# First pair of cross attention: layer-norm statistics ahead of the zero fills, fills moved back, an own transfer for the second pair, values ahead of score estimates

## The chip, the cores and the metric

The kernel runs on one core of a Trainium2 chip. The metric is device microseconds (us) of one execution of the whole program, taken as the median of several runs. TensorE (PE in the profile) multiplies matrices into PSUM, VectorE (DVE), ScalarE (ACT) and GpSimd (POOL) do the elementwise work, and SyncE (SP) issues the transfers. The engines run at the same time, each in its own program order, and wait for each other on semaphores.

## The reference

`x` has 16 sequences of 128 rows and 256 columns, and `ctx_1024` gives each of them a context of the same shape. All of it is fp32. The part around the change is the first line, cross attention of 16 heads of width 16. The second line is two layers of rotary local attention and gated feed-forward, which the change doesn't touch.

```python
x = x + xattn(layernorm(x), ctx, ctx)      # Q = LN(x) Wq.T + bq; K, V from ctx; softmax(Q K.T / 4) V; Wo, bo
x = x + ffn_block(layernorm(x))            # two layers: local attention with window 128, then gelu-gated FFN
```

## The kernel before

The 16 sequences go through cross attention in 8 pairs, in a software pipeline that is written out by hand. Each engine has a function `x_step(p)`, run for p = -1, 0, 1, ... 8 (pairs 2 to 5 in a loop). In step p, pair p ("here") gets its scores, exponentials and weighted values, pair p + 1 ("head") gets its layer norm output transposed and its Q, K and V made, and pair p - 1 ("tail") is normalised and added to x. A step has two halves, b = 0 and b = 1. Step -1 has a head only (pair 0), and so it shows the whole latency of one pair, with nothing to fill TensorE.

What pair 0 passes through, with the lines of the profile:

- SP (L406 to L418) issues on one queue, in this order: x of pair 0, `consts` (identity and two mask columns), the cross attention weights `wx`, the context of pair 0, eight small tensors that all count on `vectors_loaded` (biases, selectors, rotary tables), x of all other pairs in one transfer (`x_rest_loaded`), the context of pair 1, and 2 MB of attention weights into `stage`.
- DVE's prologue casts the identity to bf16 (L1077), zeroes two value tiles `V_pad` (L1085) and a small tile `x_nm` (L1086, `fills_made`), casts the causal mask (L1077), then does pair 0's statistics in `ln_stats` (L1096 and L1100), waits for POOL's 1/sqrt in `ln_power` (L1467 and L1469), and writes the normalised pair `z_sb` in `ln_apply` (L1107). Then it waits for all eight vectors, multiplies the rotary tables (L1176) and makes the masked query bias `bq_sb` (L1179), on which ACT's copy of Q waits.
- POOL fills the causal mask, serves `ln_power` for pair 0, then zeroes eight tiles `qm_hi`/`qm_lo` of the later self attention (L1491), and enters `x_step(-1)`: `ln_power` for pair 1, then the bf16 copies `QM_bf` (L1510) and `K_bf` (L1512) of pair 0. Only step 0 waits for the 2 MB of attention weights, adds the output bias and splits a piece of those weights (L1502, L1472, L1474).
- PE transposes `z_sb` (L472) and the context (L479), makes Q and K (L486, `project_q`, `project_k`), in half b = 1 makes an estimate of the scores in bf16 (L521, `x_guess`), from which DVE takes row maxima (L1133, `x_max`), and then V (L505, `project_v`). Step 0 begins with the exact scores (L532) less the maximum (L537), on which ACT's exponential `x_E` (L862) waits.

PE waits for everything of the prologue ahead of its first transpose:

```python
pe.wait_ge(g.consts_loaded, 16)
pe.wait_ge(g.ident_bf_made, 1)
pe.wait_ge(g.fills_made, 1)
```

Of the kernel before, what the change touches and what calls it, by code (L numbers as in the profile page):

```python
# [7 lines left out]
B, S, D = 16, 128, 256  # L8
# [51 lines left out]
class Signals:  # L60


    def __init__(self, sem):

        self.consts_loaded = sem("consts_loaded")
        self.x_first_loaded = sem("x_first_loaded")
        self.x_rest_loaded = sem("x_rest_loaded")
# [4 lines left out]
        self.ctx1_loaded = sem("ctx1_loaded")  # L72
        self.vectors_loaded = sem("vectors_loaded")
# [135 lines left out]
def program(nc, x, ctx, wx, bx, bv, bo, watt, scales, rot, wffn, lng, b1, consts, select, out):  # L209
# [195 lines left out]
    def _(sp):  # L405
# [4 lines left out]
        for dst, src in ((bx_sb[:, :, :], bx), (bv_sb[:, :], bv.partition_broadcast(P)), (select_sb[:, :], select),  # L410
# [5 lines left out]
        sp.dma_start(x_all[:, 2:B, :], x_dram[:, 2:B, :]).then_inc(g.x_rest_loaded, 16)  # L416
        sp.dma_start(ctx_sb[1][:, :, :], ctx_dram[:, 2:4, :]).then_inc(g.ctx1_loaded, 16)
# [29 lines left out]
    def _(pe):  # L447
# [139 lines left out]
        def x_step(p):  # L587
# [5 lines left out]
            for b in range(2):  # L593
# [15 lines left out]
                if here and b == 1:  # L609
                    x_weighted(p, 0)  # L610
# [4 lines left out]
                if heads and b == 1:  # L615
                    x_guess(head, 0)
# [3 lines left out]
                if heads and b == 1:  # L620
                    project_v(head)
                if here and b == 1:
                    x_weighted(p, 1)
# [451 lines left out]
    def _(dve):  # L1075
# [6 lines left out]
        dve.wait_ge(g.consts_loaded, 16)  # L1082
        copy(ident_bf[:, :], ident).then_inc(g.ident_bf_made, 1)
        for i in range(2):
            last = nc.vector.memset(V_pad[i][:, :, :, :, :], 0.0).then_inc((g.y_ffn_ready, g.ffn_out_ready)[i], FIRST)  # L1085
        nc.vector.memset(x_nm[0][:, :], 0.0).then_inc(g.fills_made, 1)  # L1086
        dve.wait_ge(g.causal_made, 2)
        copy(causal[:, :, :], causal32[:, :, :]).then_inc(g.causal_made, 1)

        def ln_stats(h):  # L1090

            if h.j is None and h.c < 2:
                dve.wait_ge((g.x_first_loaded, g.x_rest_loaded)[h.c], 16)
# [78 lines left out]
        ln_stats(Step(0))  # L1172
        ln_apply(Step(0))
        dve.wait_ge(g.vectors_loaded, 8 * 16)
        for l in range(DEPTH):
            last = nc.vector.tensor_tensor(rot_scaled[:, l, :, :, :], rot_scaled[:, l, :, :, :], rot_tab[:, :, :, :], ALU.mult)  # L1176
        last.then_inc(g.rot_scaled_made, 1)
# [4 lines left out]
        def x_step(p):  # L1182
# [3 lines left out]
            for b in range(2):  # L1186
# [26 lines left out]
                if (head + 1).within(1, PAIRS) and b == 1:  # L1213
                    ln_apply(head + 1)
                if final and b == 1:
# [481 lines left out]
```

## Time and profile before

| | us |
|---|---|
| time, median of 3 runs (lowest to highest) | 816.59 (814.41 to 818.35) |
| the profiled execution: its time; its span | 818.16; 816.4 |
| granted TensorE clock, mean of the profiled execution | 0.982 of full |
| TensorE busy | 743.0 (91%) |
| VectorE, ScalarE, GpSimd busy | 607.0, 446.3, 461.7 |
| TensorE busy in the first 13 us | 0.03 |
| bytes moved by DMA; of them in the first 24 us | 19.85 MB; about 6 MB |

The page of the profile gives busy times over the whole span. Those say little about a change at the start of the program. The rows further down are from the timeline (start, duration, engine, line, operation, and in brackets the idle time of the engine before it with what ended it), from tables by window (busy time of each engine in a stretch, granted clock, DMA share), and from the list of transfers (time from issue to landing). A time t in the timeline is us from the span's start.

### The profile page before, as it was taken

What the parts mean: (1) busy time and instruction counts of PE and PEld (TensorE: products, weight loads), DVE (VectorE), ACT (ScalarE), POOL (GpSimd) and SP (SyncE); (2) the same over time, 40 slices, a digit from 0 to 9 for tenths busy, and PEclk for the clock granted to TensorE, in tenths of its full rate; (3) what the DMA queues carried; (4) which work ended last, traced back from release to release, by engine and by line L of the source; (5) the groups of instructions that cost most, each with busy time, mean ns of one, the idle gap of its engine ahead of it and who ended that gap; (6) DMA issues with size and microseconds to landing.
All of it is one profiled execution on the core that took longest, in us unless ns stands there. A gap on an engine that the chain in (4) does not pass through costs nothing. (4 is left out here: it accounts for less than half of the span.)

```text
span 816.4 us, 18474 instructions
## 1 busy us (share of the span) xinstructions
PE 743.0 (91%) x6448; PEld 613.7 (75%) x6448; DVE 607.0 (74%) x1281; ACT 446.3 (55%) x896; POOL 461.7 (57%) x532
## 2 busy tenths in 40 slices
PE   3799999877999999997899998899999998799998
PEld 2678887665877777786688886677778787588887
DVE  4456767557899999998555746899999999566543
ACT  2333443325777777776344533776776776443332
POOL 2323443238898989993034425898898997022030
PEclk9899999999999999999999999999999999999999
DMA  8100000110000000000300020000000000000000
GB/s 302 63 16 16 14 13 0 56 56 1 5 5 6 6 3 6 7 5 7 109 1 0 0 110 1 1 7 5 6 4 5 6 5 7 8 17 13 26 26 26
DMA packets 12592, 19.85 MB, mean 24 GB/s; under 512 B 928, under 2 KB 11648, under 8 KB 11904
## 3 DMA queue, kind: packets, MB, share of 16 engines
q1 hardware_dynamic: 12544, 19.21, 6.8%
q8 instruction: 30, 0.49, 0.3%
q14 instruction: 18, 0.15, 0.1%
HBM read 15.03 MB, written 2.10 MB: 21 GB/s over the span
## 5 line engine op out<-in xcount | busy, mean ns | idle before, releaser
L1527 POOL TENSOR_TENSOR rnorm<-ss,neg_half 128x8 f32<-128x8 f32 x64 | 106.9, 1670 | 6.2 <-POOL ss L1524 1.8
L450 PE MATMUL bank<-att_hi,hT_hi 128*128 128x512 f32 x188 | 82.8, 441 | 6.4 <-DVE hT_lo L1080 6.2
L1534 POOL TENSOR_TENSOR qk<-qk_a,qk_b 128x512 f32<-128x512 f32 x60 | 76.9, 1281 | 0.0
L928 ACT ACTIVATE squares<-bank 128x512 f32<-128x512 f32 x62 | 37.0, 597 | 72.6 <-PE bank L452 71.1
L862 ACT ACTIVATE x_E<-bank_set 128x1024 f32<-128x1024 f32 x32 | 31.0, 1021 | 80.8 <-PE bank_set L537 80.8
L452 PE MATMUL bank<-att_hi,hT_lo 128*128 128x512 f32 x188 | 74.9, 399 | 0.0
L451 PE MATMUL bank<-att_lo,hT_hi 128*128 128x512 f32 x188 | 74.6, 397 | 0.0
L1133 DVE TENSOR_REDUCE x_nm<-bank_set 128x8 bf16<-128x1024 f32 x32 | 37.7, 1219 | 43.4 <-PE bank_set L521 43.4
L1540 POOL TENSOR_TENSOR qk<-qk,rnorm 128x512 f32<-128x512 f32 x64 | 66.7, 1043 | 2.9
L1467 POOL TENSOR_SCALAR rstd<-mv 128x2 f32<-128x2 f32 x16 | 3.1, 192 | 105.2 <-DVE mv L1100 56.9
L1080 DVE TENSOR_TENSOR qm_lo<-bank,qm_hi 64x256 fp32r<-64x256 f32 x128 | 53.6, 419 | 11.3 <-ACT k_hi L857 10.4
L1545 POOL TENSOR_SCALAR_AFFINE_SELECT E<-E 128x512 f32<-128x512 f32 x64 | 41.1, 642 | 25.9 <-ACT E L953 25.9
L857 ACT ACTIVATE p<-E 128x512 f16<-128x512 f32 x64 | 40.3, 630 | 28.1 <-POOL E L1545 28.1
L1577 POOL TENSOR_SCALAR rstd<-mv 128x4 f32<-128x4 f32 x8 | 1.6, 194 | 92.9 <-DVE mv L1360 92.9
L457 PE MATMUL bank_set<-qm_hi,k_hi 128*128 128x256 f32 x128 | 41.7, 326 | 13.0 <-issue 7.7
L1029 ACT ACTIVATE gel<-bank,b_sb 128x512 f32<-128x512 f32 x24 | 16.5, 689 | 65.7 <-PE bank L452 65.7
L1524 POOL TENSOR_SCALAR ss<-ss 128x8 f32<-128x8 f32 x64 | 25.1, 393 | 47.4 <-DVE ss L1250 44.4
L1080 DVE TENSOR_TENSOR p<-E,p 128x512 f16<-128x512 f32 x64 | 51.2, 800 | 0.3 <-ACT p L857 0.3
L1250 DVE TENSOR_REDUCE ss<-squares 128x8 f32<-128x512 f32 x64 | 43.5, 680 | 10.1 <-ACT squares L928 9.9
L450 PEld LDWEIGHTS bank<-att_hi,hT_hi 128*128 128x128 f32 x188 | 36.0, 191 | 19.3 <-DVE hT_lo L1080 9.0
L857 ACT ACTIVATE qm_hi<-bank 64x256 fp32r<-64x256 f32 x128 | 47.5, 371 | 3.5 <-PE bank L667 1.6
L450 PE MATMUL bank_set<-ffn_hi,u_hi 128*128 128x256 f32 x160 | 48.4, 303 | 0.7 <-DVE u_lo L1080 0.7
(174 smaller groups left out, 2627.7 us busy)
## 6 DMA issues: line engine op xcount, KB each, us to landing
stage<-in_wffn SPq DMA_DIRECT2D x2, 2176.0 KB, 8.5
stage<-in_watt SPq DMA_DIRECT2D x2, 2048.0 KB, 10.9
ctx_sb<-in_ctx SPq DMA_DIRECT2D x8, 256.0 KB, 2.7
out<-y_all SPq DMA_DIRECT2D x8, 256.0 KB, 2.1
y_shift<-y_all SPq DMA_DIRECT2D x32, 63.5 KB
x_all<-in_x SPq DMA_DIRECT2D x1, 1792.0 KB, 11.2
wx_sb<-in_wx SPq DMA_DIRECT2D x1, 1024.0 KB, 6.0
select_sb<-in_select SPq DMA_DIRECT2D x1, 384.0 KB, 6.6
```

The costliest lines, as they stand in the source:

```text
L450: nc.tensor.matmul(out_ap, l_hi, r_hi, start=first, stop=False)
L451: nc.tensor.matmul(out_ap, l_hi, r_lo, start=False, stop=False)
L452: return nc.tensor.matmul(out_ap, l_lo, r_hi, start=False, stop=last)
L457: nc.tensor.matmul(out_ap, k_h, q_h, start=True, stop=False)
L857: return nc.scalar.activation(o, i, ACT.Copy)
L1080: return nc.vector.tensor_tensor(o, a, b, ALU.subtract)
L1133: nc.vector.tensor_reduce(x_nm[q % 2][:, :].rearrange("p (i n) -> p i n", i=2), bank_set[q % 2][:, :, :].rearrange("p i (n t) -> p i n t", ...
L1250: nc.vector.tensor_reduce(ss[:, n, :], squares[:, n, :].rearrange("p (h d) -> p h d", h=H), AX.X, ALU.add).then_inc(g.sums_done, 1)
L1527: nc.gpsimd.tensor_tensor(rnorm[:, n, :], ss[:, n, :], neg_half[:, 0:H], ALU.pow).then_inc(g.rnorm_ready, 1)
L1534: nc.gpsimd.tensor_tensor(qk[a.slot][:, n, :], qk_a[:, n, :], qk_b[:, n, :], ALU.add).then_inc(g.qk_sum, 1)
L1540: nc.gpsimd.tensor_tensor(v, v, broadcast(rnorm[:, n, :].unsqueeze(2), [P, H, HD]), ALU.mult).then_inc(g.qk_ready, 1)
L1545: nc.gpsimd.affine_select(out=E[h][:, :, :], in_=E[h][:, :, :], compare_op=ALU.is_ge, fill=0.0, base=0, pattern=[[0, 4], [1, P]], channel_ ...
```

## The change

Five edits, all about the start of the program, up to pair 0's exponential:

1. DVE's prologue begins with `ln_stats` of pair 0. The identity cast and the zeroing of `V_pad[0]` come behind it, and the zeroing of `V_pad[1]` and `x_nm` and the cast of the causal mask come behind `ln_apply`. The rotary product, with its wait for all vectors, moves to the end of DVE's step -1. The query bias waits only for the first two vectors, which have a semaphore of their own (`biases_loaded`).
2. POOL's eight zero fills of `qm_hi`/`qm_lo` move behind `x_step(-1)`.
3. In POOL's step -1 the `ln_power` of pair 1 moves behind the two bf16 copies of pair 0.
4. x of pair 1 and its context are two transfers of 256 KB each, ahead of the six remaining vectors. The rest of x follows with 12 sequences in place of 14.
5. In PE's step -1 `project_v` comes ahead of `x_guess`.

PE and POOL get a wait for the six vectors in step 0, where they first read them.

```diff
-        for dst, src in ((bx_sb[:, :, :], bx), (bv_sb[:, :], bv.partition_broadcast(P)), (select_sb[:, :], select),
+        sp.dma_start(bx_sb[:, :, :], bx).then_inc(g.biases_loaded, 16)
+        sp.dma_start(bv_sb[:, :], bv.partition_broadcast(P)).then_inc(g.biases_loaded, 16)
+        sp.dma_start(x_all[:, 2:4, :], x_dram[:, 2:4, :]).then_inc(g.x_second_loaded, 16)
+        sp.dma_start(ctx_sb[1][:, :, :], ctx_dram[:, 2:4, :]).then_inc(g.ctx1_loaded, 16)
+        for dst, src in ((select_sb[:, :], select),
...
-        sp.dma_start(x_all[:, 2:B, :], x_dram[:, 2:B, :]).then_inc(g.x_rest_loaded, 16)
-        sp.dma_start(ctx_sb[1][:, :, :], ctx_dram[:, 2:4, :]).then_inc(g.ctx1_loaded, 16)
+        sp.dma_start(x_all[:, 4:B, :], x_dram[:, 4:B, :]).then_inc(g.x_rest_loaded, 16)
...
                 if here and b == 1:
+                    if p.j is None and p.c == 0:
+                        pe.wait_ge(g.vectors_loaded, 6 * 16)
                     x_weighted(p, 0)
...
-                if heads and b == 1:
+                first = p.j is None and p.c == -1
+                if heads and b == 1 and not first:
                     x_guess(head, 0)
...
                     project_v(head)
+                if first and b == 1:
+                    x_guess(head, 0)
...
-        dve.wait_ge(g.consts_loaded, 16)
-        copy(ident_bf[:, :], ident).then_inc(g.ident_bf_made, 1)
-        for i in range(2):
-            last = nc.vector.memset(V_pad[i][:, :, :, :, :], 0.0).then_inc((g.y_ffn_ready, g.ffn_out_ready)[i], FIRST)
-        nc.vector.memset(x_nm[0][:, :], 0.0).then_inc(g.fills_made, 1)
-        dve.wait_ge(g.causal_made, 2)
-        copy(causal[:, :, :], causal32[:, :, :]).then_inc(g.causal_made, 1)
...
         ln_stats(Step(0))
+        dve.wait_ge(g.consts_loaded, 16)
+        copy(ident_bf[:, :], ident).then_inc(g.ident_bf_made, 1)
+        nc.vector.memset(V_pad[0][:, :, :, :, :], 0.0).then_inc(g.y_ffn_ready, FIRST)
         ln_apply(Step(0))
-        dve.wait_ge(g.vectors_loaded, 8 * 16)
-        for l in range(DEPTH):
-            last = nc.vector.tensor_tensor(rot_scaled[:, l, :, :, :], rot_scaled[:, l, :, :, :], rot_tab[:, :, :, :], ALU.mult)
-        last.then_inc(g.rot_scaled_made, 1)
+        nc.vector.memset(V_pad[1][:, :, :, :, :], 0.0).then_inc(g.ffn_out_ready, FIRST)
+        nc.vector.memset(x_nm[0][:, :], 0.0).then_inc(g.fills_made, 1)
+        dve.wait_ge(g.causal_made, 2)
+        copy(causal[:, :, :], causal32[:, :, :]).then_inc(g.causal_made, 1)
+        dve.wait_ge(g.biases_loaded, 2 * 16)
...
+                if p.j is None and p.c == -1 and b == 1:
+                    dve.wait_ge(g.vectors_loaded, 6 * 16)
+                    for l in range(DEPTH):
+                        last = nc.vector.tensor_tensor(rot_scaled[:, l, :, :, :], rot_scaled[:, l, :, :, :], rot_tab[:, :, :, :],
+                                                       ALU.mult)
+                    last.then_inc(g.rot_scaled_made, 1)
...
         ln_power(Step(0), rstd[:, 0:2], mv[:, 0:2, 1:2].squeeze(2), g.var_ready, g.eps_added, g.rstd_ready)
-        for t in (qm_hi, qm_lo):
-            for i in range(2):
-                for h in range(2):
-                    last = nc.gpsimd.memset(f(t[i][h][:, :, :, :]), 0.0)
-        last.then_inc(g.qm_zeros_made, 1)
...
+            if first:
+                ln_power(Step(1), rstd[:, 0:2], mv[:, 0:2, 1:2].squeeze(2), g.var_ready, g.eps_added, g.rstd_ready)
 
         x_step(Step(-1))
+        for t in (qm_hi, qm_lo):
+            for i in range(2):
+                for h in range(2):
+                    last = nc.gpsimd.memset(f(t[i][h][:, :, :, :]), 0.0)
+        last.then_inc(g.qm_zeros_made, 1)
```

VectorE from the start of the program to pair 0's keys, before:

```order
L1077 CAST ident_bf<-const_sb 128x128
L1085 MEMSET V_pad 128x1024 x2
L1086 MEMSET x_nm 128x4
L1077 CAST causal<-causal 128x512
L1096 BN_STATS bn<-x_all 128x6 x2
L1100 BN_AGGR mv<-bn 128x2 x2
L1107 TENSOR_SCALAR z_sb<-x_all,mv,rstd 128x256 x2
L1176 TENSOR_TENSOR rot_scaled<-rot_scaled,rot_tab 128x256 x2
L1179 TENSOR_SCALAR bq_sb<-bx_sb,const_sb 128x2 x2
L1115 TENSOR_SCALAR K<-bank,bx_sb 128x256 x2
```

The same place of VectorE in the changed kernel (its line numbers are its own):

```order
L1098 BN_STATS bn<-x_all 128x6 x2
L1102 BN_AGGR mv<-bn 128x2 x2
L1087 CAST ident_bf<-const_sb 128x128
L1177 MEMSET V_pad 128x1024
L1109 TENSOR_SCALAR z_sb<-x_all,mv,rstd 128x256 x2
L1179 MEMSET V_pad 128x1024
L1180 MEMSET x_nm 128x4
L1087 CAST causal<-causal 128x512
L1185 TENSOR_SCALAR bq_sb<-bx_sb,const_sb 128x2 x2
L1117 TENSOR_SCALAR K<-bank,bx_sb 128x256 x2
```

The statistics moved from behind both fills to the front, one fill stands in the time in which POOL makes 1/sqrt, and the other stands between `z_sb` and the small fill that releases PE.

GpSimd from pair 0's 1/sqrt to its step 0, before:

```order
L1469 TENSOR_TENSOR rstd<-rstd,neg_half 128x2
L1491 MEMSET qm_hi 128x512 x4
L1491 MEMSET qm_lo 128x512 x4
L1467 TENSOR_SCALAR rstd<-mv 128x2
L1469 TENSOR_TENSOR rstd<-rstd,neg_half 128x2
L1510 CAST QM_bf<-QM 128x1024
L1512 CAST K_bf<-K 128x512
L1502 TENSOR_TENSOR x_all<-x_all,bo_sb 128x512
```

And in the changed kernel:

```order
L1481 TENSOR_TENSOR rstd<-rstd,neg_half 128x2
L1520 CAST QM_bf<-QM 128x1024
L1522 CAST K_bf<-K 128x512
L1479 TENSOR_SCALAR rstd<-mv 128x2
L1481 TENSOR_TENSOR rstd<-rstd,neg_half 128x2
L1530 MEMSET qm_hi 128x512 x4
L1530 MEMSET qm_lo 128x512 x4
L1511 TENSOR_TENSOR x_all<-x_all,bo_sb 128x512
```

The eight fills and pair 1's 1/sqrt now stand behind the two casts on which PE's score estimate waits.

## Rows read from the trace of the kernel before

**Rows 1.** Busy time by window, cross attention after its first pair (window, length, busy)

```profile
30.00:130.00 100.00, 98.36 (x1476) 80.55 (x1476) 61.66 (x126) 43.17 (x65) 34.17 (x47) 1.00 0.05 15
```

**Rows 2.** Timeline from the start to PE's first work (start, duration, operation, idle before)

```profile
3.75 0.23 DVE L1077 CAST ident_bf<-const_sb 128x128 bf16<-128x128 f32 x1 [3.75 <-DMA const_sb<-in_consts]
4.14 0.91 DVE L1085 MEMSET V_pad<- 128x1024 f32 x1 [0.16 <-issue]
...
6.38 0.75 DVE L1096 BATCH_NORM_STATS2 bn<-x_all 128x6 f32<-128x256 f32 x2
...
7.17 0.25 DVE L1100 BATCH_NORM_AGGREGATE mv<-bn 128x2 f32<-128x6 f32 x2
...
8.57 1.92 POOL L1491 MEMSET qm_hi<- 128x512 f32 x4
8.65 4.17 DVE L1107 TENSOR_SCALAR z_sb<-x_all,mv,rstd 128x256 f32<-128x256 f32 x2 [1.24 <-POOL rstd L1469]
...
12.97 1.09 PE L472 MATMUL bank<-const_sb,z_sb 128*128 128x128 f32 x4 [12.97 <-DVE z_sb L1107]
```

**Rows 3.** Timeline from pair 0's Q to its exponential

```profile
14.83 2.69 PE L486 MATMUL bank<-zT,wx_sb 128*128 128x256 f32 x8
...
17.35 1.89 PE L486 MATMUL bank<-cT,wx_sb 128*128 128x256 f32 x8
...
19.28 0.88 DVE L1115 TENSOR_SCALAR K<-bank,bx_sb 128x256 f32<-128x256 f32 x2 [4.45 <-PE bank L486]
...
22.13 1.04 POOL L1510 CAST QM_bf<-QM 128x1024 bf16<-128x1024 f32 x1
23.11 0.61 POOL L1512 CAST K_bf<-K 128x512 bf16<-128x512 f32 x1
...
23.87 0.61 PE L521 MATMUL bank_set<-K_bf,QM_bf 32*128 32x128 bf16 x16 [4.63 <-POOL K_bf L1512]
...
24.42 3.78 PE L505 MATMUL bank<-wx_sb,cT 128*128 128x256 f32 x8
24.54 2.36 DVE L1133 TENSOR_REDUCE x_nm<-bank_set 128x8 bf16<-128x1024 f32 x2 [3.43 <-PE bank_set L521]
...
28.13 2.02 PE L532 MATMUL bank_set<-QM,K 32*128 32x256 f32 x16
...
29.04 0.73 DVE L1107 TENSOR_SCALAR z_sb<-x_all,mv,rstd 128x256 f32<-128x256 f32 x2
...
30.74 1.94 ACT L862 ACTIVATE x_E<-bank_set 128x1024 f32<-128x1024 f32 x2 [11.19 <-PE bank_set L537]
```

**Rows 4.** By window, as PE idles and works again: length, busy PE to POOL, granted clock

```profile
20.00:24.00 4.00, 0.13 (x8) 0.16 (x12) 1.07 (x5) 0.00 (x0) 2.45 (x4) 0.89 0.73 295
24.00:28.00 4.00, 4.00 (x24) 2.74 (x18) 2.36 (x2) 0.00 (x0) 3.08 (x3) 0.50 0.01 4
```

**Rows 5.** Timeline, pair 1: exact scores, and the values' projection of the same form

```profile
36.87 1.15 PE L532 MATMUL bank_set<-QM,K 32*128 32x256 f32 x16
...
41.86 1.99 PE L505 MATMUL bank<-wx_sb,cT 128*128 128x256 f32 x8
```

**Rows 6.** Timeline, SP's issue of pair 0's x and context

```profile
0.81 0.44 SPq L406 DMA_DIRECT2D x_all<-in_x  x1
...
2.27 0.43 SPq L409 DMA_DIRECT2D ctx_sb<-in_ctx  x1
```

**Rows 7.** Transfers issued in the first 3 us, KB and us to landing

```profile
x_all<-in_x SPq DMA_DIRECT2D x1, 256.0 KB, 2.7
ctx_sb<-in_ctx SPq DMA_DIRECT2D x1, 256.0 KB, 6.3
```

**Rows 8.** Timeline, first work behind the vectors and behind the attention weights, pair 2's 1/sqrt

```profile
13.80 0.76 DVE L1176 TENSOR_TENSOR rot_scaled<-rot_scaled,rot_tab 128x256 f32<-128x256 f32 x2 [0.98 <-DMA rot_scaled<-in_scales]
...
24.75 1.26 POOL L1502 TENSOR_TENSOR x_all<-x_all,bo_sb 128x512 f32<-128x512 f32 x1 [1.03 <-DMA stage<-in_watt]
...
38.88 0.19 POOL L1467 TENSOR_SCALAR rstd<-mv 128x2 f32<-128x2 f32 x1 [10.97 <-DVE mv L1100]
```

More of the change, by code:

```diff
@@ L66, in __init__ @@
         self.x_first_loaded = sem("x_first_loaded")
+        self.x_second_loaded = sem("x_second_loaded")
         self.x_rest_loaded = sem("x_rest_loaded")
@@ L72, in __init__ @@
         self.ctx1_loaded = sem("ctx1_loaded")
+        self.biases_loaded = sem("biases_loaded")
         self.vectors_loaded = sem("vectors_loaded")
@@ L1080, in sub @@
             return nc.vector.tensor_tensor(o, a, b, ALU.subtract)
-        dve.wait_ge(g.consts_loaded, 16)
-        copy(ident_bf[:, :], ident).then_inc(g.ident_bf_made, 1)
-        for i in range(2):
-            last = nc.vector.memset(V_pad[i][:, :, :, :, :], 0.0).then_inc((g.y_ffn_ready, g.ffn_out_ready)[i], FIRST)
-        nc.vector.memset(x_nm[0][:, :], 0.0).then_inc(g.fills_made, 1)
-        dve.wait_ge(g.causal_made, 2)
-        copy(causal[:, :, :], causal32[:, :, :]).then_inc(g.causal_made, 1)
         def ln_stats(h):
-            if h.j is None and h.c < 2:
-                dve.wait_ge((g.x_first_loaded, g.x_rest_loaded)[h.c], 16)
+            if h.j is None and h.c < 3:
+                dve.wait_ge((g.x_first_loaded, g.x_second_loaded, g.x_rest_loaded)[h.c], 16)
             wait_apart(dve, g.z_ready, h.times(1), g.wait_carried)
@@ L1499, in x_step @@
             if here:
+                if p.j is None and p.c == 0:
+                    pool.wait_ge(g.vectors_loaded, 6 * 16)
                 pool.wait_ge(g.z_ready, p.times(1, 1))
@@ L1503, in x_step @@
                 split_weights(att_hi, att_lo, p.times(WATT // PAIRS), WATT // PAIRS, g.att_w_hi, g.att_w_made, p.times(1, 1))
-            if (head + 1).within(1, PAIRS):
+            first = p.j is None and p.c == -1
+            if (head + 1).within(1, PAIRS) and not first:
                 ln_power(head + 1, rstd[:, 0:2], mv[:, 0:2, 1:2].squeeze(2), g.var_ready, g.eps_added, g.rstd_ready)
```

## The prediction, made before the changed kernel was run

> **What bounds the kernel now.** I read the tables by window first, to see whether time won at the start reaches the end. From 30 us on, TensorE is busy for 98.36 of 100 us in cross attention [rows 1], each of its later stages waits for the stage before and for nothing at a fixed time, and so a shift of the first exponential should move all that follows. The first 30 us are another matter: TensorE does nothing until 12.97 and then waits in turn for one engine after another. There a chain of single operations is the bound, and the timeline is the view to read. A change of 0.5% (about 4.1 us) is what a measurement of this kernel can tell from none.
>
> What the reader is to see in it:
> - DVE starts at 3.75, when the constants have landed, and zeroes two tiles before it looks at x, whose statistics run from 6.38 to 7.42 [rows 2]. But x of pair 0 is issued at 0.81 and takes 2.7 to land, so it is there at 3.5 [rows 6, 7]. That is 2.9 us of avoidable wait.
> - `z_sb`, two operations that take 0.73 elsewhere [rows 3], takes 4.17 here, from 8.65 to 12.82 [rows 2]. It starts 0.08 after POOL's train of eight fills (the row shown and a second one of four, 3.79 us together) and ends after it. VectorE was held for the whole train: 3.44 us lost.
> - After K is kept at 20.16, POOL begins `QM_bf` only at 22.13, since it serves pair 1's 1/sqrt first, and PE idles from 19.24 to 23.87 [rows 3].
> - TensorE's granted clock then falls to 0.50 (1.2 GHz) [rows 4], and V takes 3.78 where the same eight matmuls take 1.99 at full clock (2.4 GHz); the exact scores take 2.02 against 1.15 [rows 3, 5]. V ends at 28.2, after the maxima (26.90), so the slow V is what pair 0's scores wait for.
>
> **The start, to PE's first transpose.** Statistics start at 3.5. Their end is 1.04 later, and from their start to `z_sb` the trace has 2.27 (6.38 to 8.65), so POOL's result is there at 5.8. Meanwhile DVE has the identity cast (from 3.75 to the first fill's end at 5.05 there are 1.30 us of two operations and a gap): 4.6 + 1.3 = 5.9. `z_sb`, now with no POOL work beside it, 6.0 to 6.7. PE still waits for `fills_made`, which costs the second fill (0.16 gap, 0.91) and a small one: 7.85, plus the 0.15 from the last DVE result to PE. PE starts at **8.0** instead of 12.97, a gain of 4.97. The context is issued at 2.27 and lands 6.3 later, 8.6 [rows 6, 7], in time for its transposes behind those of z. The query bias needs two small vectors that were issued just behind it; ACT asks for it only at 12.6. What stands between PE's start and the result can't shrink much further, as the context is nearly as late.
>
> The trace has no row in which a DVE fill runs beside POOL's 1/sqrt. I take no delay, as the nearest row with both engines active that shows none (DVE's maxima at 24.54, 2.36 long, beside POOL's add at 24.75) suggests; the upper bound is a whole fill, 0.9 us, since the train of fills held `z_sb` for all its length. The Trainium skill (SBUF — State Buffer, Who interferes with whom) says that one engine's instruction holds the pair of ports shared by VectorE and GpSimd, and the other blocks fully; it names `tensor_scalar` among those that may need the pair, and lets a DVE instruction with at most one SBUF input outside the 2-port modes go free. For `z_sb` the trace agrees with that rule: 4.17 against 0.73. For the fill the two readings are 0.9 us apart, and that is rival 4.
>
> **From there to the exponential.** From PE's start to K kept the trace has 7.19 (12.97 to 20.16): K kept at 15.2. V, now first, takes 1.99 to 17.25. `K_bf` is no bound: POOL, free of the fills, starts `QM_bf` at 14.6, as soon as ACT has copied Q, and ends both (1.04 and 0.61) at 16.3. The estimate and its way to DVE take 0.67 (23.87 to 24.54, at the slow clock, so an upper bound): 17.9. Maxima 2.36: 20.3, plus 0.1. From exact scores to exponential the trace has 2.61, less 0.87 if the clock is full: 1.74. So `x_E` starts at **22.1** instead of 30.74 [rows 3]: a gain of 8.6.
>
> **Values ahead of estimates** isn't free within that sum. With the clock full, the estimate could run at 16.3, but waits for V until 17.25, and the exact scores come about 1.0 later than the other order would give. It pays only if V would otherwise end behind the maxima, as it did at the slow clock. It does fill PE's idle time: what is left is about 1 us before V and 2.5 before the scores, against 4.6 before.
>
> **The clock at the start** is the largest unknown. Q takes 2.69 and K, the same form, 1.89 [rows 3]: the first few Q matmuls ran slowly though the record says full clock. So TensorE starts slow and becomes fast some 3 us after its first work. Nothing in the trace ties that moment to my new start. The best case is as before (cost 0), the worst is Q and K both at V's slow 3.78: 7.56 against 4.41, cost 3.15. I take 0.6, near the row of this kernel. Were the moment unrelated to my new start, any cost from 0 to 3.15 would be as likely, with a mean of 1.6; that is rival 5. The Trainium skill (TensorE: Matmul & The Clock Gate, Part 1) says so: the monitor's window runs freely and isn't reset by a kernel's start. This trace, one execution, can't show it.
>
> **What is moved and hidden.** POOL's train (3.8) with the 1/sqrt ahead of it would run from 17.4 to 21.2. `z_sb` of pair 1 is ready to run at 21.2 (maxima 20.3, V copies 0.9), so just clear; if it were held a second time, PE needs it only at 22.6, and the next estimate needs both exponentials, at 24. The rotary product (0.76) comes behind it on DVE and delays nothing before 24. It waits for all vectors: before, they were there at 13.80 [rows 8]; the 512 KB now ahead of them cost 1.7 at the 295 GB/s of [rows 4], so they are there at 15.5, six us before DVE asks. PE's and POOL's new waits for them are later still. The two transfers for pair 1 are asked for at 15.2 (x) and 22.6 (context); they stand in the queue between the context of pair 0 (8.6) and the vectors (15.5). All of x stands where it did. POOL's step 0 starts when the 2 MB of weights have landed, at 24.75 before and now [rows 8], and its 3.1 us end at 27.9, while the next result that PE needs of POOL, pair 2's 1/sqrt and the casts behind it, is asked for at 38.88 - 8.6 = 30.3. That work ate into nothing before and has 2.4 us left.
>
> Sum: 8.6 - 0.6 = **8.0 us**. The profiled execution would take 818.16 - 8.0 = 810.2. It lies 1.6 above the median of the runs, 816.59, so I say **808.6**.
>
> **Rivals.**
> 1. The clock stays low or falls again in the gaps (2.5 us before the scores), so that pair 0 runs at half clock throughout. For it: the fall at an idle time of 4.6 us, and the slow start. Against: the gaps of the following pairs leave the clock at 1.00 [rows 1]. Price: Q and K 3.15, V 1.8, scores 0.87, together 5.8 of the 8.6. Gain 2.8, time 813.8, counted as no change. Chance 0.09.
> 2. The gain is won at 22 us and lost later, in a place where the self attention's half-clock stretches fall otherwise. For it: a mean clock of 0.982 over 816.4 us means some 29 us at half clock, of which the first stage has 7, so such stretches exist and may move. Against: the same stages stand in the same order. It would have to cost 4 us or more; time 813 to 816. Chance 0.03.
> 3. **Slower.** The 2 MB of attention weights land late, behind a queue that SP now fills with one more transfer. POOL waits for them in step 0, with pair 2's 1/sqrt and pair 1's casts queued behind, and PE's estimates behind those. It decides from a landing past 24.7 + 2.4 = 27.1 on, and each us beyond is lost. To be slower by 0.5% it must be past 27.1 + 8.0 + 4.1 = 39, time 820.7 or more. Against: the same bytes are asked for, from the same start, and the queue was never empty before 22 us. Chance 0.03 with all other ways to be slower.
> 4. The order does less than it says. `fills_made` keeps PE behind both fills (priced above at 1.1 us), and DVE's first fill holds POOL's 1/sqrt: PE starts at 8.9, the time is 809.5. Chance 0.13.
> 5. The clock rises at a moment of its own: gain 8.6 - 1.6 = 7.0, time 809.6. For and against it there is one execution, in which the slow part was short. Chance 0.12.
>
> **Numbers.** The forecast holds 0.60, and rivals 4 and 5, of the same sign, 0.25. The gain of these three lies between 8.6 - 3.15 - 0.9 = 4.6 and about 9.5 (a shorter way of the estimate, no slow matmuls at all). With 1.5 for the scatter of medians that is 805.6 to 813.5. I give 805.0 to 813.0, which leaves out part of rival 1 and rivals 2 and 3. Chances: faster 0.87 (the forecast, rivals 4 and 5, and a little of 1 and 2), same 0.10, slower 0.03.
>
> **What would show it.** Right: first transpose at 8.0 and `z_sb` of 0.7; K kept near 15.2; no DMA ahead of pair 1's statistics; no window of clock 0.50 before 30; V in 2.0; first exponential at 22 to 23; and the same distance from it to the end as before, 785.7. Wrong: V of 3.8; `z_sb` of pair 1 of several us beside the eight fills; POOL's step 0 starting well past 25; or an end that moved by less than the first exponential did.

## The result, and the profile after

| | kernel before | changed kernel |
|---|---|---|
| median of 13 runs (lowest to highest), us | 816.59 (813.75 to 821.68) | 809.91 (808.34 to 813.95) |
| profiled execution: time; span, us | 818.16; 816.4 | 810.61; 808.9 |
| mean granted clock of it | 0.982 | 0.987 |

The ratio of the changed kernel to the one before is 0.9917, with a 95% interval of 0.9894 to 0.9939. Timed a second time it was 0.9898 (0.9872 to 0.9923), with medians of 809.42 (5 runs) and 816.57 (9 runs). So the change is faster by 0.6 to 1.3%, some 7 us, where 8.0 was forecast, and 808.6 stood against 809.9.

The timeline of the changed kernel, from its start to K of pair 0 kept (start, duration, engine, line, operation, idle before), answers to [rows 2] and the first half of [rows 3]:

```profile
3.66 0.75 DVE L1098 BATCH_NORM_STATS2 bn<-x_all 128x6 f32<-128x256 f32 x2 [3.66 <-DMA x_all<-in_x]
...
4.96 0.91 DVE L1177 MEMSET V_pad<- 128x1024 f32 x1 [0.16 <-issue]
5.18 0.72 POOL L1481 TENSOR_TENSOR rstd<-rstd,neg_half 128x2 f32<-128x2 f32 x1
...
5.93 0.73 DVE L1109 TENSOR_SCALAR z_sb<-x_all,mv,rstd 128x256 f32<-128x256 f32 x2
...
6.83 0.91 DVE L1179 MEMSET V_pad<- 128x1024 f32 x1 [0.16 <-issue]
...
8.02 1.09 PE L477 MATMUL bank<-const_sb,z_sb 128*128 128x128 f32 x4 [8.02 <-DVE x_nm L1180]
...
10.27 1.12 PE L484 MATMUL bank<-const_sb,ctx_sb 128*128 128x128 f32 x4 [1.17 <-DMA ctx_sb<-in_ctx]
...
11.18 3.25 PE L491 MATMUL bank<-zT,wx_sb 128*128 128x256 f32 x8
...
14.27 1.89 PE L491 MATMUL bank<-cT,wx_sb 128*128 128x256 f32 x8
...
16.20 0.88 DVE L1117 TENSOR_SCALAR K<-bank,bx_sb 128x256 f32<-128x256 f32 x2 [4.95 <-PE bank L491]
```

The statistics run at 3.66 instead of 6.38, right behind their transfer. `z_sb` takes 0.73 instead of 4.17. POOL's 1/sqrt (5.18 to 5.90) runs beside DVE's fill (4.96 to 5.87), and neither is longer than alone. PE starts at 8.02; the forecast was 8.0. Then comes a wait that the forecast didn't have: the context's transposes start at 10.27, 1.17 us of idle PE, released by a transfer.

From there to pair 0's exponential, for the second half of [rows 3] and for [rows 8]:

```profile
17.13 1.99 PE L510 MATMUL bank<-wx_sb,cT 128*128 128x256 f32 x8 [0.97 <-DVE K L1117]
...
19.06 0.40 PE L526 MATMUL bank_set<-K_bf,QM_bf 32*128 32x128 bf16 x16
...
19.51 2.36 DVE L1135 TENSOR_REDUCE x_nm<-bank_set 128x8 bf16<-128x1024 f32 x2 [1.50 <-PE bank_set L526]
...
21.92 1.15 PE L537 MATMUL bank_set<-QM,K 32*128 32x256 f32 x16 [2.46 <-DVE x_nm L1135]
22.57 0.82 DVE L1109 TENSOR_SCALAR z_sb<-x_all,mv,rstd 128x256 f32<-128x256 f32 x2
...
23.66 1.94 ACT L872 ACTIVATE x_E<-bank_set 128x1024 f32<-128x1024 f32 x2 [7.19 <-PE bank_set L542]
...
24.41 1.27 POOL L1511 TENSOR_TENSOR x_all<-x_all,bo_sb 128x512 f32<-128x512 f32 x1 [1.48 <-DMA stage<-in_watt]
```

V takes 1.99 where it took 3.78, the exact scores 1.15 where they took 2.02. The exponential starts at 23.66 instead of 30.74, 7.1 us earlier. POOL's step 0 starts at 24.41, where it started at 24.75 before, and costs nothing. Against [rows 4], the clock stays at full in the window in which PE waits for the maxima (length, busy PE, PEld, DVE, ACT, POOL, granted clock, DMA share, GB/s):

```profile
20.00:24.00 4.00, 2.08 (x33) 1.73 (x34) 4.00 (x10) 0.34 (x1) 2.93 (x7) 1.00 0.82 336
```

In the 100 us behind, the counterpart of [rows 1] has PE busy for the same 98.36:

```profile
22.50:122.50 100.00, 98.36 (x1470) 80.28 (x1466) 63.21 (x131) 43.17 (x65) 37.27 (x50) 1.00 0.06 18
```

The last exponential of cross attention starts at 157.9 instead of 165.0, again 7.1 earlier, and the span ends 7.5 earlier. What is won at the start arrives at the end.

### The profile page after: what moved, and what is told of

Read it like the earlier page. It is cut to its first block and busy times, and to the rows that moved or that the text cites. A ratio compares the mean times of both kernels' runs of the same rounds, so it can differ in the third digit from the quotient of the medians.

```text
span 808.9 us, 18444 instructions
## 1 busy us (share of the span) xinstructions
PE 738.8 (91%) x6416; PEld 612.2 (76%) x6448; DVE 602.1 (74%) x1281; ACT 446.3 (55%) x896; POOL 461.4 (57%) x532
```

## The experiments

The start is a chain of single operations, so the profile of one execution times each link to hundredths, while the whole time scatters by several us. In all runs the readings are therefore the links of the chain: PE's start, the start of Q, the end of K, the start of pair 0's exponential. A ratio with an interval rests on several runs; where only one run was timed, its time is called single, to be held against the 807.96 to 813.95 of the changed kernel's runs. Where an edit is said to be made, all else is the changed kernel, but for one run that starts from the kernel before.

### POOL's fills back in their old place

```diff
         ln_power(Step(0), rstd[:, 0:2], mv[:, 0:2, 1:2].squeeze(2), g.var_ready, g.eps_added, g.rstd_ready)
+        for t in (qm_hi, qm_lo):
+            for i in range(2):
+                for h in range(2):
+                    last = nc.gpsimd.memset(f(t[i][h][:, :, :, :]), 0.0)
+        last.then_inc(g.qm_zeros_made, 1)
...
         x_step(Step(-1))
-        for t in (qm_hi, qm_lo):
...
```

> The changed kernel with one edit undone: POOL's eight zero fills stand again behind pair 0's 1/sqrt. Theory (a train of POOL fills holds the first z_sb to its end): the train runs from 5.9 to 9.7, z_sb ends near 10.1 instead of 6.7, and V_pad's second fill follows, so PE starts at 11.4 instead of 8.0. The 1.2 us that PE then waited for the context are absorbed, so the first exponential is 2.2 us later than the changed kernel's 23.66, at 25.9, and the time about 2 us longer (ratio to before 0.994). Rival (z_sb was slow because DVE's own operations or the DMA load held it): z_sb takes 0.7 to 1 us, PE starts at 8.0 and the exponential at 23.7.

Ratio to before 0.9958 (0.9938 to 0.9977), median 814.47 of 10 runs. Its timeline, and its window from 20 to 24:

```profile
5.99 2.20 POOL L1503 MEMSET qm_hi<- 128x512 f32 x4
...
6.07 1.66 DVE L1109 TENSOR_SCALAR z_sb<-x_all,mv,rstd 128x256 f32<-128x256 f32 x2
...
8.14 2.20 POOL L1503 MEMSET qm_lo<- 128x512 f32 x4
...
8.73 0.67 DVE L1087 CAST causal<-causal 128x512 bf16<-128x512 f32 x1
...
10.95 3.75 PE L491 MATMUL bank<-zT,wx_sb 128*128 128x256 f32 x8
...
14.49 2.30 PE L491 MATMUL bank<-cT,wx_sb 128*128 128x256 f32 x8
...
22.56 2.09 PE L537 MATMUL bank_set<-QM,K 32*128 32x256 f32 x16 [2.46 <-DVE x_nm L1135]
...
25.65 1.94 ACT L872 ACTIVATE x_E<-bank_set 128x1024 f32<-128x1024 f32 x2 [8.91 <-PE bank_set L542]
```

```profile
20.00:24.00 4.00, 1.54 (x21) 1.22 (x16) 3.85 (x9) 0.00 (x0) 0.00 (x0) 0.77 0.81 334
```

`z_sb` was slow, as the theory said, but took 1.66 and not 4.2: its two operations (1.05 and 0.69) got in between POOL's fills, of which the third and the fourth took 0.66 each instead of 0.52. Of the second four, the two beside VectorE's fill took 0.52, and one beside the cast of the causal mask 0.79; the cast itself took 0.67 instead of 0.42. That the train holds `z_sb` to its end is what one trace shows, not a rule. PE started 1.1 later, at 9.08, and the context was there in time, so Q started at 10.95, no later than in the changed kernel. The exponential came 2.0 later all the same, at 25.65, which is the number that was expected, for another reason: Q and K ran slowly for longer (5.84 from Q's start to K's end, against 4.98), and the clock fell (0.52 from 22 to 25), in the same idle time of 2.46 us in which it stayed up in the changed kernel. Over all its runs this undoing costs about 4 us, more than its one profile explains at the start; the later stages of that execution were slower too, with 654.9 from the last exponential to the end against 651.0, at a mean clock of 0.979.

### VectorE's prologue in the old order

```diff
-        ln_stats(Step(0))
         dve.wait_ge(g.consts_loaded, 16)
         copy(ident_bf[:, :], ident).then_inc(g.ident_bf_made, 1)
         nc.vector.memset(V_pad[0][:, :, :, :, :], 0.0).then_inc(g.y_ffn_ready, FIRST)
-        ln_apply(Step(0))
         nc.vector.memset(V_pad[1][:, :, :, :, :], 0.0).then_inc(g.ffn_out_ready, FIRST)
         nc.vector.memset(x_nm[0][:, :], 0.0).then_inc(g.fills_made, 1)
         dve.wait_ge(g.causal_made, 2)
         copy(causal[:, :, :], causal32[:, :, :]).then_inc(g.causal_made, 1)
+        ln_stats(Step(0))
+        ln_apply(Step(0))
```

> The changed kernel with VectorE's prologue in the old order (identity, both V_pad fills, x_nm, causal mask, then statistics and z_sb of pair 0), all else as changed. Theory (the context's landing at 10.2 is now what Q waits for): z_sb ends at 9.4, PE starts at 9.55, the context's transposes at 10.6 instead of 10.27, and the first exponential is only 0.3 to 0.4 us later than 23.66, so the statistics' move earns little of the gain by itself. Rival (the prologue's order earns what the forecast gave it): PE's start is 1.5 later and the exponential is 1.5 later too, at 25.2.

```profile
9.76 1.09 PE L477 MATMUL bank<-const_sb,z_sb 128*128 128x128 f32 x4 [9.76 <-DVE z_sb L1109]
...
11.63 2.78 PE L491 MATMUL bank<-zT,wx_sb 128*128 128x256 f32 x8
...
23.63 1.94 ACT L872 ACTIVATE x_E<-bank_set 128x1024 f32<-128x1024 f32 x2 [7.19 <-PE bank_set L542]
```

PE started at 9.76, 1.74 later than with the statistics ahead, and Q at 11.63, only 0.45 later than in the changed kernel's first profile, where the context was late. But in two other profiles with the statistics ahead the context was there at once and Q started at 9.8 and 9.9. So the edit is worth 0.45 to 1.8 us at Q's start, as the context lands: the theory holds beside the changed kernel's first profile, and the rival beside those in which the context was early. That the exponential came at 23.63 is chance: Q and K took 4.50 in that execution. The single time was 811.44.

### The estimate ahead of the values

```diff
-                if heads and b == 1 and not first:
+                if heads and b == 1:
                     x_guess(head, 0)
...
-                if first and b == 1:
-                    x_guess(head, 0)
```

> The changed kernel with the estimate ahead of the values again on PE. Theory (at full clock V ahead of the estimate costs): the estimate runs at 18.2 instead of 19.06, the maxima start 0.85 earlier, V hides under them, and the first exponential comes at 22.8 instead of 23.66. Rival (V first keeps TensorE's clock up): in the idle time before the estimate, 2.1 us from 16.2, the granted clock falls, a window shows 0.50, V takes 3.8 and the exponential comes at 24 or later.

```profile
14.12 0.88 DVE L1114 TENSOR_SCALAR K<-bank,bx_sb 128x256 f32<-128x256 f32 x2 [3.80 <-PE bank L491]
...
16.20 0.40 PE L526 MATMUL bank_set<-K_bf,QM_bf 32*128 32x128 bf16 x16 [2.12 <-POOL K_bf L1519]
...
18.93 1.94 POOL L1527 MEMSET qm_lo<- 128x512 f32 x4
...
19.72 1.61 DVE L1106 TENSOR_SCALAR z_sb<-x_all,mv,rstd 128x256 f32<-128x256 f32 x2
...
20.80 1.94 ACT L869 ACTIVATE x_E<-bank_set 128x1024 f32<-128x1024 f32 x2 [6.41 <-PE bank_set L542]
...
21.39 0.66 PE L477 MATMUL bank<-const_sb,z_sb 128*128 128x128 f32 x4 [0.18 <-DVE z_sb L1106]
```

From the start of keeping K (14.12) to the exponential it took 6.68. In the changed kernel it was 7.46 (16.20 to 23.66), and 7.46 again in its two repeats. So V ahead of the estimate costs 0.78 us in the chain. The rival fell: PE idled 2.12 before the estimate and no window showed a lower clock. Nor did one in any of the three later versions with this order. The new thing is in `z_sb` of pair 1: it met POOL's moved fills, took 1.61, and PE waited 0.18 for it. The exponential at 20.80 owes 2.1 of its 2.9 us over the changed kernel's first profile to a context that was in time and to a short Q (2.56), which are luck, and 0.78 to the order. The single time was 807.91.

### Pair 1's 1/sqrt ahead of the casts

```diff
-            if (head + 1).within(1, PAIRS) and not first:
+            if (head + 1).within(1, PAIRS):
                 ln_power(head + 1, ...)
...
-            if first:
-                ln_power(Step(1), ...)
```

> The changed kernel with pair 1's 1/sqrt ahead of pair 0's two casts again on POOL. Theory (the casts are what the estimate waits for as soon as they end behind V): from K kept, statistics of pair 1 take 1.0, POOL's two operations 1.2, the casts 1.6, so the estimate starts 3.9 after K kept instead of 1.9 to 2.0, and the exponential 8.5 after K kept instead of 6.6. PE idles 1.9 us before the estimate and 2.5 before the scores. Rival (POOL has slack there): 6.6 again.

```profile
16.23 0.88 DVE L1117 TENSOR_SCALAR K<-bank,bx_sb 128x256 f32<-128x256 f32 x2 [4.30 <-PE bank L491]
...
20.82 0.41 PE L526 MATMUL bank_set<-K_bf,QM_bf 32*128 32x128 bf16 x16 [1.67 <-POOL K_bf L1522]
...
23.68 2.09 PE L537 MATMUL bank_set<-QM,K 32*128 32x256 f32 x16 [2.46 <-DVE x_nm L1135]
...
26.77 1.94 ACT L872 ACTIVATE x_E<-bank_set 128x1024 f32<-128x1024 f32 x2 [10.57 <-PE bank_set L542]
```

The estimate started 4.6 behind the start of keeping K (the changed kernel: 2.86), 1.7 us later, as expected to 0.2. The clock fell as well (0.73 in the window 21 to 22, 0.50 from 24 to 28), the exact scores took 2.09 instead of 1.15, and the exponential came 10.5 behind, not 8.5 + 0.9. The single time was 814.95. So this edit, one line moved behind two, carries 1.7 us of chain. That it also keeps the clock up is not shown, since the clock fell in the run with the fills back too, where the idle times were those of the changed kernel. What the two runs have in common is that Q and K were slow longest in them, 5.65 and 5.84, against 4.50 to 5.18 in the five traces with V first in which the clock stayed up. Whether that has to do with the fall is open.

### Pair 1's transfers behind the vectors, or none of their own

```diff
-        sp.dma_start(x_all[:, 2:4, :], x_dram[:, 2:4, :]).then_inc(g.x_second_loaded, 16)
-        sp.dma_start(ctx_sb[1][:, :, :], ctx_dram[:, 2:4, :]).then_inc(g.ctx1_loaded, 16)
         for dst, src in ((select_sb[:, :], select),
...
+        sp.dma_start(x_all[:, 2:4, :], x_dram[:, 2:4, :]).then_inc(g.x_second_loaded, 16)
+        sp.dma_start(ctx_sb[1][:, :, :], ctx_dram[:, 2:4, :]).then_inc(g.ctx1_loaded, 16)
         sp.dma_start(x_all[:, 4:B, :], x_dram[:, 4:B, :]).then_inc(g.x_rest_loaded, 16)
```

> The changed kernel with the two new transfers of pair 1 (x and context) behind the six vectors instead of ahead of them. Theory (they share the queue's bandwidth with pair 0's context and delay it from 8.6 to 10.2): the context lands near 8.6 to 8.9, PE doesn't wait before its transposes, and the first exponential comes 1.2 us earlier than 23.66, at 22.4 to 22.6 if the slow part of Q is as long; pair 1's x is there by 16 and delays nothing. Rival (the context is late for another reason, the slowness of that execution's transfers): it lands at 10.2 again and nothing moves.

The list of transfers issued in the first 3 us (KB, us from issue to landing), of the changed kernel and then of this one:

```profile
ctx_sb<-in_ctx SPq DMA_DIRECT2D x1, 256.0 KB, 8.0
```

```profile
ctx_sb<-in_ctx SPq DMA_DIRECT2D x1, 256.0 KB, 7.0
```

The exponential came at 22.62, and the ratio was 0.9888 (0.9858 to 0.9917), which overlaps both ratios of the changed kernel. I took the 8.0 at first for the price of the two transfers. But the changed order gave 6.4 to 8.0 in eight traces (8.0, 6.8, 6.7, 6.4, 7.3, 7.6, 6.4, 6.8), and with no or later own transfers it was 6.2 to 7.0 in four (6.3, 7.0, 6.2, 6.6). The means differ by 0.5, and the ranges overlap. Whether the two transfers delay pair 0's context is open; that its landing varies by 1.6 us from run to run is shown.

The other variant has x of 14 sequences in one transfer again, behind the vectors:

```diff
-        sp.dma_start(x_all[:, 2:4, :], x_dram[:, 2:4, :]).then_inc(g.x_second_loaded, 16)
...
-        sp.dma_start(x_all[:, 4:B, :], x_dram[:, 4:B, :]).then_inc(g.x_rest_loaded, 16)
+        sp.dma_start(x_all[:, 2:B, :], x_dram[:, 2:B, :]).then_inc(g.x_rest_loaded, 16)
+        sp.dma_start(ctx_sb[1][:, :, :], ctx_dram[:, 2:4, :]).then_inc(g.ctx1_loaded, 16)
```

> The changed kernel without the own transfer of pair 1's x (x of 14 sequences and then pair 1's context, both behind the six vectors as in the kernel before). Theory (the large transfer lands at 19 and its statistics stand ahead of the maxima on DVE): statistics of pair 1 start at 19.0 or later, the maxima at 20.1 or later instead of 19.5, the exponential at 24.3 or later. Pair 0's context lands as in the other runs, 8.8 to 10.3. Rival (the own transfer is not needed, since its cost to pair 0's context eats its gain): the exponential comes at 23.7 or earlier.

```profile
18.08 0.76 DVE L1097 BATCH_NORM_STATS2 bn<-x_all 128x6 f32<-128x256 f32 x2 [2.39 <-DMA x_all<-in_x]
...
22.01 1.93 POOL L1529 MEMSET qm_lo<- 128x512 f32 x4
22.07 3.28 DVE L1108 TENSOR_SCALAR z_sb<-x_all,mv,rstd 128x256 f32<-128x256 f32 x2
...
25.27 2.24 DVE L1223 TENSOR_TENSOR rot_scaled<-rot_scaled,rot_tab 128x256 f32<-128x256 f32 x2
...
25.40 1.11 PE L476 MATMUL bank<-const_sb,z_sb 128*128 128x128 f32 x4 [1.14 <-DVE z_sb L1108]
```

The statistics of pair 1 waited 2.39 for the transfer and started at 18.08, and the maxima at 19.04, about a microsecond behind the estimate's end. The exponential (23.45) was no later than in the changed kernel, since this execution had K kept 1.4 earlier; relative to that it was 1.2 later (8.63 against 7.46). So far both theories could live. What neither had expected stands behind it: the first operation of pair 1's `z_sb` now fell into POOL's train of fills (to 23.94) and the second beside the add behind it, together 3.28, and the rotary product took 2.24 instead of 0.75 beside POOL's cast and subtraction. PE waited 1.14 for `z_sb`, the clock was down, and the last exponential started 137.1 behind the first instead of 134.2. The own transfer lets POOL's 1/sqrt and its train end about when DVE comes to `z_sb`. The single time was 816.25, above every run of the changed kernel; as one run it can't say how much of the gain was gone.

### The fills alone, on the kernel before

```diff
         ln_power(Step(0), rstd[:, 0:2], mv[:, 0:2, 1:2].squeeze(2), g.var_ready, g.eps_added, g.rstd_ready)
-        for t in (qm_hi, qm_lo):
...
         x_step(Step(-1))
+        for t in (qm_hi, qm_lo):
...
```

> The kernel before with one edit alone: POOL's eight zero fills moved behind step -1. Theory (each link of the first pair's chain must move, or the next one holds it): z_sb takes 0.73, PE starts at 9.5 instead of 12.97, K is kept near 16.7, but pair 1's statistics, ahead of the maxima on DVE and of the casts on POOL, wait for the one large transfer of x until 19.0. So the casts begin at 21.1 instead of 22.13, and the first exponential comes only about 1 us earlier than 30.74, at 29 to 30; the time is 1 us below before. Rival (the fills are most of the gain by themselves): the exponential comes 3 us earlier, at 27.7, and the ratio to before is 0.996.

```profile
16.20 0.88 DVE L1115 TENSOR_SCALAR K<-bank,bx_sb 128x256 f32<-128x256 f32 x2 [1.84 <-PE bank L486]
18.77 0.76 DVE L1096 BATCH_NORM_STATS2 bn<-x_all 128x6 f32<-128x256 f32 x2 [1.69 <-DMA x_all<-in_x]
...
20.83 1.04 POOL L1505 CAST QM_bf<-QM 128x1024 bf16<-128x1024 f32 x1
...
23.12 3.78 PE L505 MATMUL bank<-wx_sb,cT 128*128 128x256 f32 x8
...
27.74 1.71 DVE L1107 TENSOR_SCALAR z_sb<-x_all,mv,rstd 128x256 f32<-128x256 f32 x2
28.03 1.27 POOL L1474 TENSOR_TENSOR att_lo<-stage,att_hi 128x512 fp32r<-128x512 f32 x1
...
28.70 1.94 ACT L862 ACTIVATE x_E<-bank_set 128x1024 f32<-128x1024 f32 x2 [12.23 <-PE bank_set L537]
```

Ratio to before 0.9989 (0.9975 to 1.0002). PE started at 9.6 and K was being kept from 16.20, 3.1 us earlier than before. The statistics of pair 1, ahead of the maxima on DVE and of the casts on POOL, waited for the large transfer until 18.77. The casts began 1.3 earlier than before (20.83 against 22.13), and the clock fell in the idle time, so V took 3.78 again. Of 3.4 us that the start had won, 2.0 reached the exponential, and of the whole time about 1, with an interval that just takes in nothing at all. The theory's chain held; it put the exponential 0.3 later than it came. One more row bears on what holds `z_sb`: that of pair 1 took 1.71 here, its second operation 1.39, when the train was over and POOL cast and subtracted weights. The fills aren't the only work of POOL that it meets.

### The changed kernel again, and three versions built on the readings

> The changed kernel once more, unaltered, for the scatter between executions. Theory (the moment of TensorE's rise and the landing of pair 0's context vary from run to run): Q takes another time than 3.25 (2.6 to 3.8), the context's transposes start anywhere from 8.8 to 10.3, and with both the exponential from 22.0 to 24.3. Rival (both are set by the order of the instructions): Q 3.25, context 10.27 and exponential 23.66 within 0.2.

> The changed kernel unaltered, timed beside the two versions of this call. Both theories expect a ratio to before of 0.991 to 0.993, the first exponential between 22.0 and 24.3, and six fills or more of POOL's train done before z_sb of pair 1, which takes 0.7 to 1.0.

The two repeats gave Q 3.05 and 3.45, context transposes at 9.91 and 8.91, and exponentials at 23.09 and 22.58. The scatter of both terms between executions is shown. The time beside the first was a single 810.23.

```diff
+        for i in range(2):
+            for h in range(2):
+                nc.gpsimd.memset(f(qm_hi[i][h][:, :, :, :]), 0.0)
         ln_power(Step(0), rstd[:, 0:2], ...)
+        pool.wait_ge(g.z_ready, 1)
+        for i in range(2):
+            for h in range(2):
+                last = nc.gpsimd.memset(f(qm_lo[i][h][:, :, :, :]), 0.0)
+        last.then_inc(g.qm_zeros_made, 1)
...
         copy(ident_bf[:, :], ident).then_inc(g.ident_bf_made, 1)
+        nc.vector.memset(x_nm[0][:, :], 0.0).then_inc(g.fills_made, 1)
         nc.vector.memset(V_pad[0][:, :, :, :, :], 0.0).then_inc(g.y_ffn_ready, FIRST)
```

The estimate stands ahead of the values, as above, and no fill is left behind `x_step(-1)`.

> The changed kernel with three edits: the estimate ahead of the values again, the small x_nm fill ahead of both V_pad fills, and POOL's eight fills split, four ahead of pair 0's 1/sqrt (POOL idles there from 2.3 to 4.9) and four behind z_sb of pair 0 (POOL idles there until Q is kept). Theory (each edit takes away a wait that the traces show): PE starts at 6.8 and then waits for the context, whose landing (8.7 to 10.2) sets Q's start; the exponential comes 5.8 after K kept instead of 6.6, z_sb of pair 1 takes 0.73 and nothing waits for it; exponential at 20.8 to 22.8, time 1 to 2 us below the changed kernel. Rival (the second four fills hold DVE's V_pad fill or the mask cast, or the clock falls without V ahead): the exponential comes no earlier than the changed kernel's, with a window at 0.50 before 24.

Then also the context of pair 0 issued ahead of `wx`:

> As e10_split, and pair 0's context issued ahead of the cross attention weights. Theory (the context's landing is the start's last bound): the context lands by 5.5, PE starts at 6.8 and runs all eight transposes at once, the weights land at 8.7 to 10.2 and Q starts at 8.8 or with them, 0 to 1 us earlier than in e10_split (which needs the context's transposes between landing and Q): exponential 19.9 to 22.2, time 0.9 us below e10_split at most. Rival (the bytes ahead of Q are the same, so nothing is won): Q starts at the same time as in e10_split within 0.3.

And the first four fills ahead of POOL's wait for the constants:

> As e11_ctx_first, with the first four of POOL's fills ahead of POOL's wait for the constants, so that they run from 2.3 to 4.2 and not from 3.9 to 5.8, where they delayed pair 0's 1/sqrt by about 1.1 us. Theory (that delay was the reason why PE started at 7.9 in both versions and not at 6.8): z_sb from 5.9 to 6.6, PE starts at 6.8 and has both operands transposed by 8.7, Q starts with the landing of the weights at 8.2 to 8.8 (when they land as early as in most traces), the exponential at 19.6 to 21, and the time at most 1 us below e11_ctx_first. Rival (the start is bound by the weights' transfer): Q starts no earlier than 9.7, and the time is that of e11_ctx_first.

| kernel | PE starts | Q starts | Q to end of K | exponential | ratio to before |
|---|---|---|---|---|---|
| before | 12.97 | 14.83 | 4.41 | 30.74 | 1 |
| changed, three profiles | 8.02, 7.93, 8.04 | 11.18, 10.81, 9.90 | 4.98, 4.78, 5.18 | 23.66, 23.09, 22.58 | 0.9917, 0.9898 |
| fills split, `x_nm` early, estimate first | 7.79 | 10.05 | 4.68 | 21.44 | 0.9893 (0.9867 to 0.9919) |
| and the context first | 7.91 | 9.77 | 4.50 | 20.99 | 0.9877 (0.9847 to 0.9906) |
| and four fills ahead of the constants | 6.56 | 8.82 | 5.92 | 21.07 | 0.9893 (0.9860 to 0.9927) |

In the first two, PE didn't start at 6.8 as expected. POOL's first four fills waited for the constants and ended at 5.8, and 1/sqrt and `z_sb` stood behind them (DVE waited 1.15). That error of mine is mended in the third. With the context first, Q started 0.28 earlier than without, within the 0.3 that its rival allowed, so that edit isn't shown to earn anything. The third's timeline reads:

```profile
5.68 0.73 DVE L1106 TENSOR_SCALAR z_sb<-x_all,mv,rstd 128x256 f32<-128x256 f32 x2
...
6.56 1.08 PE L477 MATMUL bank<-const_sb,z_sb 128*128 128x128 f32 x4 [6.56 <-DVE z_sb L1106]
...
8.82 3.78 PE L491 MATMUL bank<-zT,wx_sb 128*128 128x256 f32 x8 [0.32 <-DMA wx_sb<-in_wx]
...
12.39 2.35 PE L491 MATMUL bank<-cT,wx_sb 128*128 128x256 f32 x8
...
21.07 1.94 ACT L869 ACTIVATE x_E<-bank_set 128x1024 f32<-128x1024 f32 x2 [6.44 <-PE bank_set L542]
```

PE started at 6.56, Q at 8.82 when the weights had landed, the second as expected and the first 0.24 ahead of it, and then Q took 3.78, all of it slow, and K 2.35. K ended at 14.74, later than in the version before (14.27), whose Q had started 0.95 later. The first two, timed beside the changed kernel (809.42), have medians of 809.07 and 807.46. The third, timed later beside 814.90 for the kernel before, has 806.74. With intervals of plus and minus 0.3% none of them is shown to beat the changed kernel.

One part of the change was never undone by itself, the query bias's own semaphore. In the changed kernel the last of the six vectors was issued at 9.29 and landed 5.7 later, at 15.0, while ACT began the copy of Q, which needs the bias, at 14.54. An estimate from these rows is that the old wait, with the rotary product ahead of the bias as before, would have held that copy by more than 1 us.

## Why the prediction was right

**PE's start** was right to 0.02 us: statistics right behind their transfer, 1/sqrt undisturbed beside the fill, `z_sb` at 0.73, both fills ahead of PE. The statistics started at 3.66 and not at 3.5, which put POOL's result at 5.90 instead of 5.8 and cost nothing beside DVE's own 5.9. Rival 4 fell with it. The reading it leaned on, that a DVE fill may hold POOL, met a row that shows no hold: fill 0.91, 1/sqrt 0.72, side by side. The Trainium skill (SBUF — State Buffer, Who interferes with whom) lets such an instruction, with no input from SBUF and outside the 2-port modes, go free; the trace agrees.

**The context** is the term that was mis-sized. The step "lands 6.3 later, 8.6, in time for its transposes" took one trace's landing as fixed. In the profile of the changed kernel it took 8.0, PE waited 1.17, and Q started 1.3 later than behind transposes without a wait (9.90, as in the third profile); in the two repeats Q was 0.9 late and not late. The sum should have had a term of 0 to 1.6 us here, some 0.7 in the middle. It is more than the difference between 22.1 + 0.6 = 22.7 and the 23.66 of that profile; the way from K to the exponential gave 0.3 back. Over the three profiles the exponential came 7.1, 7.65 and 8.2 earlier than before, 7.6 in the mean, against 8.0.

**The clock at the start** was put at 0.6, with bounds 0 and 3.15. In nine traces (the changed kernel three times, and the six runs that undo one of its edits), the time from Q's start to K's end was 4.29 to 5.84, mean 5.01, against 4.41 before: 0.6. Single executions lay between -0.1 and +1.4. Rival 5, that the moment is one of its own, was right about the scatter (2.56 to 3.75 for the same eight matmuls in those nine traces) and too dear with 1.6: the slow part was never as long as its far end of 3.15. The step "becomes fast some 3 us after its first work" was one trace's reading as well: Q took 3.25, 3.05 and 3.45 in the three profiles of the changed kernel, against 2.69, though Q began as far behind PE's first work or farther (1.86 to 3.16 us, against 1.86).

**From K kept to the exponential** the sum had 15.2 to 22.1, 6.9; it was 6.6 (17.08 to 23.66), mostly as the estimate's way was priced at the slow clock (0.67; it was 0.45). That V ahead of the estimate costs about 1.0 was right in sign and near in size (0.78). So one of the five edits costs time as long as the clock stays up, and no run shows that it helps to keep it up: in the four traces with the old order on top of the other edits the clock stayed at 1.00 too. The fear of rival 1, a fall of the clock in the remaining gaps, did not come true in the three profiles of the changed kernel. But it is near: with the same idle time of 2.46 us before the scores, the run with the fills back showed the fall, and the run with 1/sqrt first showed it at the start of that idle time. It would explain single times such as 813.95; that is argued, not shown.

**What was called hidden** was hidden: the rotary product, the six vectors, the weights' landing (24.41), rival 3 with it. For the fills "just clear" was nearly so, and too calm: the train ended at 22.92, 0.35 behind the start of `z_sb`. DVE came to `z_sb` of pair 1 3.4 us behind the train's start, and 0.82 was all it took. Where it came 2.65 behind, it took 1.61; at 1.9 behind, 3.28, partly beside POOL's add.

**From the exponential to the end** nothing was lost: 134.2 us to the last exponential, as before (134.3), and 651.0 from there against 651.4. Rival 2 stays as scatter: over the profiled executions this last piece lay between 651.0 and 654.9.

The predicted 808.6 and the measured 809.9 differ by 1.3 us. Of these, some 0.4 is chain: the exponential came 0.9 late, but the end came 0.5 nearer to it, which no term of the sum had, so that the two profiled executions differ by 7.55 instead of 8.0. The other 0.9 is scatter: the profile before lay 1.6 above its median, and the one of the changed kernel only 0.7. That the total came so near is thus in part luck; the order of the links is not.

## What to carry to other kernels

The first tile of a pipeline is a chain of latencies, where the share of busy time tells nothing. Write it down link by link from the timeline, and move whatever isn't needed for it (fills, tables, the next tile's service on a shared engine, the bulk of a transfer) behind it; one link alone earned about 1 us of the 7, too little to tell from nothing, since the next stood ready to hold it. A transfer's landing taken from one trace is a sample, so give it a range before building on its being in time. A shorter idle time of TensorE pays in the chain, and it can pay again in the clock that it keeps, but not surely: the same idle time left the clock up in some executions and not in others. And price an order at the clock that the changed kernel will have: V ahead of the estimate was chosen against a slow V that the other edits had already removed.

## What the runs showed of the hardware

- How long VectorE's `z_sb` is held by GpSimd isn't fixed. Two operations that take 0.73 alone took 4.17 (one of them 3.85, through nearly all of eight fills of 0.52), 1.66 and 1.61 beside the fills, 3.28 beside fills and then an add, and 1.71 beside a cast and a subtraction with no fill running. A `tensor_tensor` on VectorE with both inputs in SBUF was slowed as well, 2.24 against 0.75, while GpSimd cast and subtracted. What decides the length of the hold is open.
- Fills on VectorE were never longer beside GpSimd's work (0.91 in all traces), but its cast of the causal mask was: 0.67 to 0.81 beside GpSimd's fills in four traces, 0.42 else. In the other direction a GpSimd fill took 0.52 beside VectorE's fills, as alone, but 0.66 twice in the train that `z_sb` got into and 0.79 to 0.80 once beside the cast, and GpSimd's add of the output bias took 1.66 instead of 1.26 in the one trace (1/sqrt first) in which VectorE's rotary product ran beside its first 0.5 us.
- With the same instructions ahead of it, TensorE's rise to full clock came at different times: eight matmuls took 2.56 to 3.78, where 1.99 is full clock throughout and V took 3.78 at a granted clock of 0.50. The windows over this stretch read 1.00 in all traces, so there the durations show the slow part and the granted clock doesn't. Starting TensorE 1.3 us earlier didn't end K earlier in the one trace of it.
- An idle time of 2.46 us before the scores left the granted clock at 1.00 in five traces. In two it fell to 0.50: within that time with the fills back, and at its start, behind another idle time of 1.67, with 1/sqrt first.
- The landing of the same 256 KB transfer, with the same queue ahead of it, varied from 6.4 to 8.0 us in eight traces.
